# A fused attention and MLP layer: the key and value product with its weights stationary and 256 tokens moving, and a reordered issue of steps

## The diff under test

`KV` now keeps the weights (high and low parts of key and value weights side by side: 128 columns) stationary and moves 256 tokens; the low part of the tokens is multiplied by the 64 columns of the high weights. The result lies with features on partitions. ScalarE copies it out (`KE`), and TensorE turns it back in two transposes (`KX`) into the other half of the same bank, where VectorE reads it as before. The lists of all engines are changed too. In the lists of the first three rounds TensorE has five steps `Z` for seven, and none of them stands any longer between `KT:0` and `S.0.0:0`.

```diff
+        kvt = k_part[:].rearrange("p a u n -> p (a u n)")
...
+        kvt_full, kvt_copied = signal("kvt_full"), signal("kvt_copied")
...
+                    def low(c):
+                        nc.tensor.matmul(bank_d[0:2 * HD, 0:T], wkv[:, c, 0, :], xt_lo[:, c, :], start=False, stop=False)
+                    for c in range(DC):
+                        if c == DC - 1:
+                            low(c)
+                        last = nc.tensor.matmul(bank_d[:, 0:T], wkv[:, c, :, :].rearrange("p u n -> p (u n)"), xt_hi[:, c, :],
+                                                start=(c == 0), stop=(c == DC - 1))
+                        if c < DC - 1:
+                            low(c)
+                    last.then_inc(kvt_full[0], 1)
+                elif what == "KX":
+                    wait(pe, kvt_copied, g, 1)
                     for a in range(TILES):
-                        at = a * 4 * HD
-                        for c in range(DC):
-                            nc.tensor.matmul(bank_d[:, at:at + 4 * HD], xt_hi[:, c, a * P:(a + 1) * P],
-                                             wkv[:, c, :, :].rearrange("p u n -> p (u n)"), start=(c == 0), stop=False)
-                            last = nc.tensor.matmul(bank_d[:, at:at + 2 * HD], xt_lo[:, c, a * P:(a + 1) * P],
-                                                    wkv[:, c, 0, :], start=False, stop=(c == DC - 1))
+                        last = nc.tensor.transpose(bank_d[:, T + a * P:T + (a + 1) * P], kvt[:, a * P:(a + 1) * P], ident[:])
                     last.then_inc(kv_full[0], 1)
...
+                elif what == "KE":
+                    wait(act, kvt_full, g, 1)
+                    wait(act, kt_full, g, 0)
+                    nc.scalar.activation(kvt, bank_d[:, 0:T], ACT.Copy).then_inc(kvt_copied[0], 1)
...
-                    parts = bank_d[:, 0:TILES * 4 * HD].rearrange("p (a u n) -> p a u n", a=TILES, u=2)
+                    parts = bank_d[:, T:2 * T].rearrange("p (a u n) -> p a u n", a=TILES, u=2)
```

The lists of TensorE, the start of the first rounds and the later rounds' stretch around the product:

```diff
 FIRST tensor
-        XT.0:0 Z.0:0 XT.1:0 Z.1:0 Z.2:0 Q.0:0 Q.1:0 KV:0 KT:0 Z.3:0 Z.4:0 Z.5:0 Z.6:0 S.0.0:0 S.0.1:0 S.0.2:0 PT.0.0:0
+        XT.0:0 Z.4:0 XT.1:0 KV:0 Q.0:0 KX:0 Z.3:0 Q.1:0 KT:0 S.0.0:0 Z.6:0 S.0.1:0 S.0.2:0 Z.1:0 PT.0.0:0 S.0.3:0
...
 ORDER tensor
-        U.4:2 XT.1:0 PT.0.1:1 DN.1:2 DN.2:2 S.1.2:1 G.5:2 U.5:2 KV:0 PT.0.2:1 S.1.3:1 G.6:2 U.6:2 PT.0.3:1 DN.3:2
-        Q.0:0 Q.1:0 PV.0:1 PW.0:1 G.7:2
+        U.4:2 PT.0.1:1 S.1.2:1 XT.1:0 DN.1:2 DN.2:2 G.5:2 U.5:2 PT.0.2:1 KV:0 S.1.3:1 DN.3:2 G.6:2 KX:0 U.6:2 PT.0.3:1
         Q.0:0 Q.1:0 PV.0:1 PW.0:1 G.7:2
```

More of the change, by code:

```diff
@@ L86 @@
     "tensor": """
[L87 to L90, removed]
@@ L91 @@
-        KV:2 S.1.3:1 PT.0.3:1 G.5:0 DN.2:0 Q.0:2 U.5:0 G.6:0 Q.1:2 PV.0:1 DN.3:0 PW.0:1 U.6:0 G.7:0
+        XT.0:0 Z.4:0 XT.1:0 KV:0 Q.0:0 KX:0 Z.3:0 Q.1:0 KT:0 S.0.0:0 Z.6:0 S.0.1:0 S.0.2:0 Z.1:0 PT.0.0:0 S.0.3:0
+        S.1.0:0 PT.0.1:0 XT.0:1 S.1.1:0 S.1.2:0 XT.1:1 S.1.3:0 PT.0.2:0 KV:1 PT.0.3:0 KX:1 Q.0:1 Q.1:1 PV.0:0 PW.0:0
+        WO.0:0 PT.1.0:0 Z.5:0 KT:1 PT.1.1:0 PT.1.2:0 PT.1.3:0 PV.1:0 PW.1:0 S.0.0:1 WO.1:0 X1T.0:0 X1T.1:0 S.0.1:1
+        G.0:0 U.0:0 S.0.2:1 G.1:0 U.1:0 XT.0:2 S.0.3:1 G.2:0 U.2:0 G.3:0 XT.1:2 PT.0.0:1 S.1.0:1 DN.0:0 U.3:0 PT.0.1:1
@@ L92 @@
+        S.1.1:1  DN.1:0 G.4:0 S.1.2:1 U.4:0 KV:2 PT.0.2:1 S.1.3:1 DN.2:0 G.5:0 U.5:0 G.6:0 KX:2 DN.3:0 Q.0:2
+        PT.0.3:1 U.6:0 Q.1:2 PV.0:1 PW.0:1  G.7:0
     """,
     "scalar": """
-        SW.0:0 SW.1:0 XT.0:0 SW.2:0 W.0:0 W.1:0 XT.1:0 SW.3:0 QH.1:0 QH.0:0 W.2:0 W.3:0 SW.4:0 W.4:0 W.5:0 KH:0 W.6:0
-        KT:0 W.7:0 W.8:0 KV:0 S.0.0:0 W.9:0 W.10:0 S.0.1:0 E.0.0:0 S.0.2:0 E.0.1:0 PT.0.0:0 E.0.2:0 S.0.3:0 W.11:0
-        W.12:0 W.13:0 PT.0.1:0 S.1.0:0 E.0.3:0 S.1.1:0 XT.0:1 W.14:0 S.1.2:0 PT.0.2:0 E.1.0:0 S.1.3:0 XT.1:1 W.15:0
@@ L97 @@
[L97 to L101, removed]
@@ L102 @@
-        QH.0:2 KT:2 A1.7:0 W.33:0 PT.1.0:1 A1.8:0 W.34:0 B.6:0 PT.1.1:1 B.7:0 PT.1.2:1 W.35:0 B.8:0 PT.1.3:1 KV:2
-        A1.9:0 A1.10:0 B.9:0 O2.1:1 S.0.0:2
+        SW.0:0 XT.0:0 W.0:0 W.1:0 SW.1:0 XT.1:0 SW.2:0 SW.3:0 KE:0 W.2:0 QH.0:0 QH.1:0 W.3:0 SW.4:0 W.4:0 W.5:0 KH:0
+        W.6:0 KT:0 W.7:0 W.8:0 S.0.0:0 W.9:0 S.0.1:0 E.0.0:0 S.0.2:0 E.0.1:0 PT.0.0:0 S.0.3:0 KV:0 E.0.2:0 S.1.0:0
+        W.10:0 PT.0.1:0 XT.0:1 S.1.1:0 E.0.3:0 W.11:0 S.1.2:0 XT.1:1 E.1.0:0 PT.0.2:0 S.1.3:0 KE:1 W.12:0 PT.0.3:0
@@ new lines @@
+        E.1.1:0 W.13:0 W.14:0 QH.0:1 E.1.2:0 W.15:0 O2.0:0 QH.1:1 W.16:0 KH:1 W.17:0 E.1.3:0 W.18:0 PT.1.0:0 KT:1
+        PT.1.1:0 PT.1.2:0 PT.1.3:0 W.19:0 KV:1 W.20:0 O2.1:0 W.21:0 W.22:0 S.0.0:1 W.23:0 X1T.0:0 W.24:0 X1T.1:0
+        S.0.1:1 E.0.0:1 W.25:0 A1.0:0 S.0.2:1 E.0.1:1 A1.1:0 B.0:0 XT.0:2 S.0.3:1 E.0.2:1 A1.2:0 B.1:0 XT.1:2 PT.0.0:1
+        S.1.0:1 A1.3:0 W.26:0 PT.0.1:1 S.1.1:1 E.0.3:1 S.1.2:1 B.2:0 B.3:0 A1.4:0 W.27:0 S.1.3:1 KE:2 PT.0.2:1 E.1.0:1
+        E.1.1:1 E.1.2:1 E.1.3:1 PT.0.3:1 W.28:0 A1.5:0 W.29:0 W.30:0 QH.1:2 A1.6:0 B.4:0 KH:2 O2.0:1 W.31:0 B.5:0
@@ L104 @@
+        A1.7:0 QH.0:2 W.32:0 W.33:0 B.6:0 PT.1.0:1 W.34:0 B.7:0 PT.1.1:1 W.35:0 A1.8:0 PT.1.2:1 B.8:0 PT.1.3:1 A1.9:0
+        KT:2 A1.10:0 O2.1:1 B.9:0 S.0.0:2 E.0.0:2 S.0.1:2 A1.11:0 KV:2
     """,
     "vector": """
-        SW.0:0 SW.1:0 XT.0:0 WE.0:0 WE.1:0 WA.0:0 SW.2:0 XT.1:0 SW.3:0 WA.1:0 WE.2:0 Q.0:0 WA.2:0 Q.1:0 IN:0 WE.3:0
-        WA.3:0 WE.4:0 WA.4:0 SW.4:0 WE.5:0 WE.6:0 KV:0 KH:0 WA.5:0 WE.7:0 WA.6:0 WE.8:0 WE.9:0 WA.7:0 WA.8:0 S.0.0:0
-        WA.9:0 S.0.1:0 R.0.0:0 WE.10:0 S.0.2:0 WE.11:0 WA.10:0 R.0.1:0 PT.0.0:0 WE.12:0 PM.0.0:0 S.0.3:0 WA.11:0
@@ L109 @@
[L109 to L118, removed]
@@ L119 @@
-        WA.34:0 WE.35:0 A2.8:0 PT.1.2:1 PM.1.1:1 WA.35:0
+        XT.0:0 WE.0:0 SW.0:0 WA.0:0 WE.1:0 XT.1:0 SW.1:0 WE.2:0 SW.2:0 Q.0:0 SW.3:0 WA.1:0 WE.3:0 WE.4:0 WA.2:0 WA.3:0
+        WE.5:0 Q.1:0 KV:0 WE.6:0 WA.4:0 KH:0 WE.7:0 SW.4:0 WA.5:0 WE.8:0 WA.6:0 WE.9:0 WA.7:0 WE.10:0 IN:0 S.0.0:0 WA.8:0
+        S.0.1:0 R.0.0:0 S.0.2:0 R.0.1:0 WE.11:0 WA.9:0 S.0.3:0 PT.0.0:0 S.1.0:0 WE.12:0 WA.10:0 XT.0:1 S.1.1:0
+        PT.0.1:0 R.0.2:0 R.0.3:0 S.1.2:0 XT.1:1 PM.0.0:0 R.1.0:0 PT.0.2:0 S.1.3:0 WA.11:0 PM.0.1:0 PM.0.2:0 PT.0.3:0
@@ new lines @@
+        WE.13:0 PM.0.3:0 WA.12:0 Q.0:1 WE.14:0 KV:1 R.1.1:0 WA.13:0 WE.15:0 WA.14:0 O3.0:0 WE.16:0 Q.1:1 WA.15:0
+        WE.17:0 R.1.2:0 KH:1 WA.16:0 WE.18:0 WA.17:0 LN1.0:0 WA.18:0 R.1.3:0 WE.19:0 PT.1.0:0 PT.1.1:0 LNS.0:0
+        PT.1.2:0 PM.1.0:0 PM.1.1:0 PT.1.3:0 PM.1.2:0 PM.1.3:0 WE.20:0 WA.19:0 LN2.0:0 WE.21:0 O3.1:0 WA.20:0 WE.22:0
+        WA.21:0 S.0.0:1 WA.22:0 LN1.1:0 LNS.1:0 WE.23:0 LN2.1:0 X1T.0:0 WA.23:0 X1T.1:0 WE.24:0 S.0.1:1 R.0.0:1 A1.0:0
+        WA.24:0 A2.0:0 S.0.2:1 A1.1:0 A2.1:0 WE.25:0 XT.0:2 R.0.1:1 S.0.3:1 R.0.2:1 A1.2:0 WA.25:0 A2.2:0 PT.0.0:1
@@ new lines @@
+        S.1.0:1 XT.1:2 A1.3:0 PT.0.1:1 S.1.1:1 PM.0.0:1 A2.3:0 WE.26:0 R.0.3:1 S.1.2:1 A1.4:0 WA.26:0 WE.27:0 A2.4:0
+        S.1.3:1 WE.28:0 PT.0.2:1 WA.27:0 R.1.0:1 PM.0.1:1 WE.29:0 KV:2 PT.0.3:1 WE.30:0 A1.5:0 R.1.1:1 R.1.2:1
+        PM.0.2:1 PM.0.3:1 WA.28:0 Q.0:2 A2.5:0 WE.31:0 R.1.3:1 WA.29:0 O3.0:1 WA.30:0 WA.31:0 A1.6:0 WE.32:0 Q.1:2
+        WE.33:0 A1.7:0 A2.6:0 LN1.0:1 A2.7:0 LNS.0:1 PT.1.0:1 WE.34:0 WA.32:0 PM.1.0:1 WA.33:0 PT.1.1:1 WE.35:0
+        WA.34:0 PM.1.1:1 A1.8:0 PT.1.2:1 A2.8:0 WA.35:0
@@ L120 @@
     """,
     "gpsimd": """
[L122 to L126, removed]
+        QA:0 W.0:0 W.1:0 QH:0 W.2:0 W.3:0 W.4:0 W.5:0 N.0.0:0 W.6:0 W.7:0 W.8:0 N.0.1:0 N.0.2:0 W.9:0 N.0.3:0 W.10:0
@@ L127 @@
+        KV:0 QA:1 W.11:0 W.12:0 XB:0 N.1.0:0 W.13:0 W.14:0 QH:1 W.15:0 N.1.1:0 W.16:0 N.1.2:0 N.1.3:0 W.17:0 W.18:0
+        LNS.0:0 W.19:0 W.20:0 W.21:0 LNS.1:0 W.22:0 W.23:0 B.0:0 W.24:0 N.0.0:1 N.0.1:1 B.1:0 W.25:0 N.0.2:1 N.0.3:1
+        B.2:0 W.26:0 B.3:0 KV:1 W.27:0 XB:1 N.1.0:1 W.28:0 B.4:0 QA:2 N.1.1:1 B.5:0 QH:2 N.1.2:1 B.6:0 W.29:0 W.30:0
+        N.1.3:1 W.31:0 W.32:0 W.33:0 LNS.0:1 W.34:0 B.7:0 W.35:0 B.8:0 B.9:0 LNS.1:1 B.10:0 B.11:0 N.0.0:2
     """,
     "sync": """
-        C.1:0 C.0:0 LD:0 C.2:0 L.3:0 C.6:0 C.5:0 C.4:0 C.3:0 C.7:0 C.9:0 QP.0:0 QP.1:0 C.10:0 C.8:0 QS:0 C.11:0 C.12:0
@@ L130 @@
-        C.13:0 C.14:0 LD:1 C.20:0 C.15:0 LR:0 C.16:0 C.21:0 C.19:0 L.4:0 C.18:0 C.17:0 C.22:0 LR:1 C.24:0 C.23:0
-        C.25:0 QP.0:1 QP.1:1 QS:1 LD:2 C.30:0 C.26:0 C.32:0 C.27:0 C.33:0 C.29:0 C.28:0 C.34:0 C.31:0 C.35:0
+        C.1:0 C.0:0 C.5:0 C.2:0 C.3:0 C.7:0 C.6:0 C.4:0 C.9:0 C.8:0 L.3:0 QP.0:0 QP.1:0 C.10:0 QS:0 C.11:0 C.12:0 LD:1
+        L.4:0 C.15:0 LR:0 C.18:0 C.17:0 C.13:0 C.14:0 C.20:0 C.16:0 C.21:0 C.22:0 C.19:0 QP.0:1 QP.1:1 LD:0 C.24:0
+        QS:1 C.23:0 C.25:0 C.28:0 LD:2 C.27:0 C.29:0 C.26:0 C.30:0 C.34:0 C.32:0 C.33:0 LR:1 C.31:0 C.35:0
@@ L137 @@
     "tensor": """
-        U.7:3 WO.0:2 KT:1 DN.4:3 PT.1.0:2 G.8:3 U.8:3 PT.1.1:2 DN.5:3 G.9:3 PT.1.2:2 DN.6:3 U.9:3 PT.1.3:2 G.10:3
-        U.10:3 PV.1:2 PW.1:2 G.11:3 S.0.0:1 WO.1:2 S.0.1:1 U.11:3 DN.7:3 X1T.0:2 DN.8:3 S.0.2:1 DN.9:3 X1T.1:2 DN.10:3
```

(24 more changed lines are left out.)

## The program it belongs to

```python
q = (x @ Wq).reshape(B, L, H, hd).transpose(0, 2, 1, 3)
k = (x @ Wk).reshape(B, L, 1, hd).transpose(0, 2, 1, 3)      # one head of 32 for all queries
v = (x @ Wv).reshape(B, L, 1, hd).transpose(0, 2, 1, 3)
q, k = apply_rope(q, ROPE_DIMS), apply_rope(k, ROPE_DIMS)
scores = jnp.einsum('bhqd,bkd->bhqk', q, k[:, 0]) * scale + mask
out = jnp.einsum('bhqk,bkd->bhqd', jax.nn.softmax(scores, axis=-1), v[:, 0])
x = _layernorm(x + out.transpose(0, 2, 1, 3).reshape(B, L, D) @ Wo + bo)
gate = silu((x @ gate_wq) * gate_scale)
x = _layernorm(x + ((gate * ((x @ up_wq) * up_scale)) @ down_wq) * down_scale)
```

## Where the time went without the edit

| | before |
|---|---|
| median of three runs | 1045.09 us |
| profiled execution, its own time | 1045.32 us |
| its span in the trace | 1043.5 us |
| TensorE busy | 979.5 us (94%) |
| VectorE busy | 834.8 us (80%) |
| ScalarE busy | 598.8 us (57%) |
| GpSimd busy | 487.2 us (47%) |
| chain that ended last, by engine | PE 89%, DVE 5%, ACT 2%, issue 2%, DMA 1% |
| mean granted TensorE clock | 0.972 |

### Its profile

One profiled execution on the slowest core, in us unless ns is written; L12 is line 12 of the kernel. 1 busy time (PEld: TensorE's weight loads), 2 busy tenths in 40 slices (PEclk: granted clock), 3 DMA queues, 4 the chain that ended last, 5 costly groups with the idle time before them and its releaser, 6 DMA issues.

```text
span 1043.5 us, 22443 instructions
## 1 busy us (share of the span) xinstructions
PE 979.5 (94%) x7897; PEld 818.9 (78%) x7897; DVE 834.8 (80%) x1640; ACT 598.8 (57%) x1888; POOL 487.2 (47%) x701
## 2 busy tenths in 40 slices
PE   4476799999999999999999999999999999999996
PEld 4363577978888887978888888978888897878775
DVE  3796899878797888879787878879787897879764
ACT  3564665747466574747566565747566474657531
POOL 1444564445446354454536354444626344544532
PEclk9668899999999999999999999999999999999999
DMA  8846315160513315160513416160432416150100
GB/s 212 229 135 173 94 56 135 42 159 26 143 34 110 90 58 143 41 160 22 133 47 95 106 42 158 35 165 3 127 74 82 119 42 159 39 125 2 42 21 21
DMA packets 81185, 96.45 MB, mean 92 GB/s; under 512 B 10264, under 2 KB 61872, under 8 KB 76976
## 3 DMA queue, kind: packets, MB, share of 16 engines
q1 hardware_dynamic: 79488, 93.83, 33.8%
q10 hardware_dynamic: 1584, 1.18, 0.4%
HBM read 69.82 MB, written 25.17 MB: 91 GB/s over the span
## 4 chain that ended last, share of the span: by engine, by line
PE 89%; DVE 5%; ACT 2%; issue 2%; DMA 1%; POOL 0%; SPq 0%; DVEq 0%; POOLq 0%; ACTq 0%
PE down L720 17%; PE gu L706 16%; PE gu L707 15%; PE turned L672 7%; PE pair L629 6%; PE turned L642 5%; PE turned L556 3%; PE pair L608 3%; PE turned L558 3%; PE turned L557 3%; PE pair L609 3%; PE pair L610 3%; PE turned L592 2%; PE turned L576 1%; PE turned L692 1%
## 5 line engine op out<-in xcount | busy, mean ns | idle before, releaser
L1103 POOL TENSOR_TENSOR hid_lo<-mlp_tmp,hid_hi 128x256 fp32r<-128x256 f32 x192 | 150.0, 785 | 230.4 <-ACT hid_hi L828 229.9
L795 ACT ACTIVATE prob<-prob,top 128x128 f32<-128x128 f32 x512 | 198.1, 391 | 0.0
L1094 POOL TENSOR_TENSOR prob<-prob,recip 128x512 f32<-128x512 f32 x128 | 138.6, 1083 | 96.8 <-DVE recip L941 96.6
L706 PE MATMUL gu<-x1t_hi,gate_q 128*128 128x256 f16 x768 | 180.6, 275 | 1.7 <-DVE x1t_lo L987 1.3
L707 PE MATMUL gu<-x1t_lo,gate_q 128*128 128x256 f16 x768 | 179.4, 274 | 0.0
L706 PE MATMUL gu<-x1t_hi,up_q 128*128 128x256 f16 x768 | 179.2, 274 | 0.0
L707 PE MATMUL gu<-x1t_lo,up_q 128*128 128x256 f16 x768 | 178.8, 273 | 0.0
L720 PE MATMUL down<-down_q,hid_hi 128*128 128x512 f32 x384 | 163.2, 425 | 0.3 <-POOL hid_lo L1103 0.3
L720 PE MATMUL down<-down_q,hid_lo 128*128 128x512 f32 x384 | 151.0, 393 | 0.0
L802 ACT ACTIVATE pt<-turned 128x512 f16<-128x512 f32 x128 | 75.8, 592 | 114.7 <-PE turned L642 114.5
L822 ACT ACTIVATE mlp_tmp<-gu,half_g 128x256 f32<-128x256 f32 x192 | 90.2, 470 | 80.4 <-PE gu L707 80.4
(11 more groups left out here) (108 smaller groups left out, 2233.2 us busy)
## 6 DMA issues: line engine op xcount, KB each, us to landing
q_stack<-q_bounce SPq DMA_DIRECT2D x64, 512.0 KB, 8.1
q_bounce<-q_parts SPq DMA_DIRECT2D x128, 128.0 KB, 2.0
xin<-in_L_attn_x SPq DMA_DIRECT2D x16, 512.0 KB, 11.7
x<-in_L_attn_x SPq DMA_DIRECT2D x16, 512.0 KB, 3.4
out<-x SPq DMA_DIRECT2D x16, 512.0 KB, 2.8
turn<-const_ident SPq DMA_DIRECT2D x16, 384.0 KB, 12.0
stage<-in_L_ffn_up_w SPq DMA_DIRECT2D x12, 256.0 KB, 4.7
stage<-in_L_ffn_gate_w SPq DMA_DIRECT2D x12, 256.0 KB, 4.6
```

The source lines that it names most:

```text
L706: nc.tensor.matmul(gu[:, i % 2, u, :], w[:, i, c, :], x1t_hi[:, c, :], start=(c == 0), stop=False)
L795: last = nc.scalar.activation(prob_of[a][:, h, :], prob_of[a][:, h, :], ACT.Exp, bias=top[:, h:h + 1], accum_out=total_of[a][:, h:h + 1])
L1094: nc.gpsimd.tensor_tensor(p4, p4, recip_of[a][:, HQ * r:HQ * r + HQ].unsqueeze(2) .broadcast_to([P, HQ, P]), ALU.mult).then_inc(normalised ...
L1103: nc.gpsimd.tensor_tensor(hid_lo[:, i % HID, :], hid_t[:, i % 2, :], hid_hi[:, i % HID, :].bitcast(F32), ALU.subtract).then_inc(hid_split[ ...
```

## Expected

The prediction took TensorE to bound the later rounds: 1045.1 us less 8.8 us for the shorter product and 1.5 us for the dropped dummy steps gave 1034.8 us. It predicted 1035 us, with a range of 1030 to 1041.

## Measured

New time over old: 1.0091, so slower.

| | before | changed |
|---|---|---|
| median | 1045.4 us (4 runs) | 1055.34 us (1053.18 to 1056.1, 4 runs) |
| ratio to before, 95% interval | | 1.0091 (1.0073 to 1.0108) |
| profiled execution, its own time | 1045.32 us | 1053.18 us |
| its span | 1043.5 us | 1051.4 us |
| TensorE busy | 979.5 us | 977.4 us |

What follows compares the result with a forecast made beforehand.

Steps and rivals of the forecast that it cites:

- TensorE bounds the later rounds: Later rounds: TensorE is busy all 60 of 60 us from 600 to 660 us, so whatever it no longer issues is saved.
- The product's saving: Key and value product: 1.79 us per group less 0.9 and 0.2 us, a saving of 0.68 us per group.
- 0.11 us for each matmul: New key and value product: eight matmuls of 256 columns at 0.11 us each take 0.9 us per group.
- Turning the result back: Two transposes of `KX` per group: half of what four take, adding 0.2 us.
- the 8.8 us of the sum: Later rounds: the product's saving over thirteen of the sixteen groups comes to 8.8 us.
- the forecast expected little: First three rounds: bound by loads, weight preparation and waits between engines, so the shorter product gains little there.
- a gain of 1.5 us: First rounds: credit for four dummy steps gone ahead of the first scores, cut for the queries' DMA and possible clock loss.
- 5.21 us of dummy transposes: First rounds: four dummy steps between `KT:0` and the first scores were 5.21 us of the chain that ended last.
- The way to the other side: Whole kernel: queue stalls eat the saving and reordered first rounds run longer, about 1049 us; chance of slower 0.06.
- reordered first rounds 4 us longer at a lower clock: First rounds, part of the slower case: the new order makes them run 4 us longer at a lower clock.
- `KX` waiting for `KE`: Per group, part of the slower case: `KX` waits some 0.7 us for a late `KE`, which eats the saving.

## Afterwards

### Why the prediction was wrong

**That TensorE bounds the later rounds held.** With the new product and the old lists a round fell from 59.20 to 58.62 us, by what the product's matmuls lost (1.79 - 1.02 - 0.22 = 0.55 us), and the kernel took 1037.16 us, 0.85% under the kernel before.

**The product's saving was forecast as 0.68 us a group and a round measured 0.58 less.** The forecast took 0.11 us for each matmul of up to 256 columns, so 0.9 us for eight. They cost 1.03 us: they start 0.11 to 0.12 us apart, and the first of the block takes 0.2 us. Turning the result back cost 0.22 us, as forecast (0.2). By medians the product alone gained some 9 us, as much as the 8.8 us of the sum, but partly by luck: thirteen rounds of 0.58 us are 7.5 us, and what came on top, within the spread of the executions, came where the forecast expected little, in the first rounds. The old form's matmuls, of 128 and of 64 columns in turn, started 0.14 and 0.08 us apart, 0.112 us on average, hardly less than the 0.113 us of matmuls with 256. Loading the stationary operand of 128 columns, new for each, is the likely reason; no run varied it alone. The Trainium skill, page "TensorE: Matmul & The Clock Gate", section "LDWEIGHTS (loading the stationary operand)", has that time grow with the operand's columns alone, P / 1.2 in ns, an estimate of 107 ns for 128. The 112 ns between starts here are near it; the load's own record in the trace is longer, 192 ns (median), and overlaps its neighbours.

**The step that failed: the lists were taken as neutral in the later rounds, and as a gain of 1.5 us in the first ones.** They are the main cause of the outcome: they cost more than the product saves. With the old product and only the lists new the kernel took 1064.25 us against 1046.71 us beside it, 1.7% more. The changed kernel is the sum of a product that saves about 9 us and lists that cost about 17 to 18 us, half in the first three rounds, half in the later ones: with the first rounds' lists put back alone it took 1046.09 us, with the later rounds' alone 1047.02 us, with both (the new product alone) 1037.16 us.

**First rounds: the dummy steps were little of a cost.** The forecast read 5.21 us of dummy transposes in the chain ahead of the first scores as time to be won, and credited 1.5 us of it. In the changed kernel they are gone from there, and TensorE stands still instead, 8.2 us, for the queries on their way back from memory:

```profile
PE pair L642 <- DMA q_stack<-q_bounce: 8.2, 1, 8.2
```

Even with the queries earlier, in the kernel whose second half of query weights was prepared ahead of the first query step, this wait was 8.7 us. The last packet of the queries that the first scores need landed at 42.2 us in the kernel before, where the scores began at 43.7 us, so the dummy steps held them up by 1.5 us at most; with the new product and the old lists it was 43.4 and 44.0 us, in the changed kernel 48.4 and 48.5 us. So the queries' way through memory sets the start of the scores, and most of the dummy steps lay in its shadow. A chain that follows one engine's queue passes through whatever filler stands there. What the new lists did was to start that way late: VectorE split the second half of the query weights behind the first query step instead of ahead of it, the first scores began at 48.5 us instead of 43.7 us, and moving that one step back gave 3.5 us of the medians (1055.34 to 1051.81), of which the traces show 2.3 us at the end of the first rounds. A second delay stands at the first product with the output weights. It starts at 86.5 us in the changed kernel after 3.8 us of waiting, behind weight preparation in the queues of ScalarE and VectorE (the step of VectorE just ahead of the one awaited took 2.82 us), and at 80.2 us after 1.5 us of waiting in the kernel that has the old first lists. With the query weights' step moved back it still waited 3.8 us (from an earlier start on), so this delay is one of its own. TensorE's waits, first of the changed kernel, then of the one with the old first lists:

```profile
PE turned L560 <- DVE o_lo L977: 6.6, 4, 3.8
```

```profile
PE turned L560 <- DVE o_lo L977: 3.5, 3, 1.5
```

Its matmuls also run slower there: from the first to the start of the last of the twelve it is 4.8 us (86.53 to 91.36) against 2.6 us (80.16 to 82.77). That is the clock: behind the 3.8 us in which TensorE stood still, the granted clock is 0.50 (1.2 GHz) from 86 to 92 us, where it is 1.00 (2.4 GHz) in the other kernel. This costs 2.2 us of the 9. The windows view, first of the changed kernel, then of the one with the old first lists (the granted clock is third from the end):

```profile
86.00:92.00 6.00, 5.46 (x12) 3.80 (x12) 6.00 (x10) 2.68 (x10) 5.59 (x6) 0.50 0.24 70
```

```profile
80.00:83.00 3.00, 2.84 (x12) 2.17 (x12) 3.00 (x7) 3.00 (x13) 1.61 (x3) 1.00 0.13 34
```

The first rows of the product in the changed kernel:

```profile
86.53 0.77 PE L560 MATMUL turned<-wo_hi,o_hi 128*128 128x512 f32 x1 [3.78 <-DVE o_lo L977]
87.10 0.63 PE L561 MATMUL turned<-wo_lo,o_hi 128*128 128x512 f32 x1
```

and in the kernel with the old first lists:

```profile
80.16 0.47 PE L560 MATMUL turned<-wo_hi,o_hi 128*128 128x512 f32 x1 [1.52 <-DVE o_lo L977]
80.47 0.40 PE L561 MATMUL turned<-wo_lo,o_hi 128*128 128x512 f32 x1
```

Which step of the lists makes this second delay was not tried; it is read from the traces alone, and so is the clock's share.

**Later rounds: 0.62 us a round at the seams.** The forecast took the time of a step to be the same wherever it stands. It isn't. Two transposes of the keys took 0.14 us of the queue between steps of 32-bit operands and 0.37 us between the two value products, the first of which took 0.10 us more as well. With the keys' step put back alone (and the split that feeds it) the round fell from 59.24 to 59.04 us and the kernel from 1055.34 to 1051.43 us. It is not the count of changes between 16-bit and 32-bit operands: three more of them, added to the fast kernel, cost 0.09 us a round together, and the kernel took 1037.9 us. The remaining 0.4 us a round (59.04 against 58.62 us with the old later lists) is spread. About 0.1 us is a slower pace of the query matmuls, 118 ns between starts for 113, which the kernel with the keys' step put back had in all nine rounds summed. 0.12 us sit at `G.9` to `U.9`, whose order on TensorE did not change; what makes them longer stays open, lateness of another engine being the guess. The rest lies at steps that have other neighbours than before: a score step, for one, takes 0.47 us behind a down product and 0.56 us behind a transpose.

**The way to the other side that the forecast named was half right.** It named reordered first rounds 4 us longer at a lower clock. They were 9 us longer, and the clock had 2.2 us of that, at one product; the clock's mean over the whole kernel, 0.972, did not change. Its other half, `KX` waiting for `KE`, didn't happen: `KX` shows no wait in the waits view of the changed kernel.

### What to carry to other kernels

Where matmuls that move 64 or 128 columns start no closer together than those with 256 (here 0.112 and 0.113 us), it can pay to turn the product so that the weights stand and the tokens move; here that was worth 0.85% by itself, transposes back included. A change that comes with a new order of steps is two changes: time them apart, for a good product can hide under a bad list. Before counting filler in a chain as time to win, look what else the step behind it waits for, and when that arrives; and before moving a short step, look at what its neighbours on TensorE are, since a round at 60.00 of 60 us busy still differed by 1.2 us between lists and products.
